# Constants of GpSimd made after the first kernel factors, and the last output tile stored in quarters

### What is the reference?

```python
x = x + _L0(x, ...)      # a long convolution (length 1024) with a computed kernel K, plus u*D, then a length mask
x = x + _L1(x, ids)      # einsum('bsi,boi->bso', x, weight[ids]): one 1024x1024 weight per sequence, of 16
x = x + _L2(x, ids)      # the same with other weights and ids
x = x + _L3(x, ids)      # gated MLP, 1024 -> 2752 -> 1024, with low-rank additions (LoRA) by sequence
# K of L0, per channel h:
dtA = A * dt[:, None]
Ct = Cc * (jnp.exp(dtA) - 1.0) / A
P = dtA[:, :, None] * jnp.arange(length)
K = 2.0 * jnp.einsum('hn,hnl->hl', Ct, jnp.exp(P)).real
```

### What does the change do?

GpSimd makes nine of its constants as before, then gathers the inner LoRA factors of the first eight sequences, waits until VectorE has made the first group's factors (`ge_ready`), and only then makes the others (`tri`, `seqs`, `steps`, `spare`, the spare part of X, `ident`); the other eight gathers follow. In the last stage, the first two banks of `d3` are added to the tile by an own operation before the last side panel is cut, the other two after it. The last tile is stored in four transfers of two blocks (before: four, two, two). The functions from `picked` to `down_loads` move with it unchanged; they are left out of the diff here.

```diff
@@ -418,6 +418,7 @@
         resid_in = [sem(f"resid_in{j}") for j in range(2)]
         y_out = sem("y_out")
         last_out = sem("last_out")
+        half_taken = sem("half_taken")
 
         block = ctx.enter_context(nc.Block())
         KBANK = 6
@@ -707,11 +708,13 @@
                     load_projection(1, 1)
 
             end = (NST - 1) * NTAKE
-            for k, (ready, o, width) in enumerate(((10, 0, 4), (12, 4, 2), (14, 6, 2))):
-                mine = slice(o, o + width)
+            sp.wait_ge(half_taken, 1)
+            sp.dma_start(out[NTILE - 1, :, :, 0:2], resid[1][:, :, 0:2]).then_inc(last_out, 16)
+            for ready, o in ((10, 2), (12, 4), (14, 6)):
+                mine = slice(o, o + 2)
                 sp.wait_ge(taken, end + ready)
                 sp.dma_start(out[NTILE - 1, :, :, mine], resid[1][:, :, mine]).then_inc(last_out, 16)
-            sp.wait_ge(last_out, 48)
+            sp.wait_ge(last_out, 64)
 
 
         @block.gpsimd
@@ -733,6 +736,77 @@
                 pool.memset(quarter[NS:P, i:i + 1], lower).then_inc(consts, 1)
             pool.wait_ge(consts, 9)
...
+            for s in range(SEQ // 2):
+                gather_inner(0, s, slice(0, SPLIT))
+
+
+            pool.wait_ge(ge_ready, 1)
             pool.memset(tri[:], 1.0).then_inc(consts, 1)
             pool.iota(seqs[:], pattern=[[1, B]], base=0, channel_multiplier=0,
                       allow_small_or_imprecise_dtypes=True).then_inc(consts, 1)
@@ -747,77 +821,11 @@
             pool.affine_select(out=tri[:], in_=tri[:], compare_op=ALU.is_ge, fill=0.0, base=-1,
                                pattern=[[1, B], [-1, B]], channel_multiplier=0).then_inc(consts, 1)
 
...
             pool.memset(ident[:], 0.0).then_inc(ident_set, 1)
             pool.wait_ge(ident_set, 1)
             pool.affine_select(out=ident[:], in_=ident[:], compare_op=ALU.not_equal, fill=1.0, base=0,
                                pattern=[[-1, P]], channel_multiplier=1).then_inc(ident_set, 1)
-            for s in range(SEQ):
+            for s in range(SEQ // 2, SEQ):
                 gather_inner(0, s, slice(0, SPLIT))
             for s in range(SEQ):
                 pool.wait_ge(conv_done, 2 * s + 1)
@@ -2006,10 +2014,20 @@
                 if n == 39:
                     dve.wait_ge(taken, st * NTAKE + 4)
                     take_carry(st, 3, 1, 1)
-                if n == NSIDE - 1:
+                if n == NSIDE - 1 and st < NST - 1:
                     dve.wait_ge(panel_done, sides(st, SIDE_AT["l22"]))
                     dve.wait_ge(taken, st * NTAKE + 7)
                     take(st, "d3", 0, 1)
+                elif n == NSIDE - 1:
+                    take(st, "d3", 0, 1, range(2, 4))
+
+            def take_first_half(st):
+
+                dve.wait_ge(panel_done, sides(st, SIDE_AT["l22"]))
+                dve.wait_ge(taken, st * NTAKE + 7)
+                base = BANKS["d3"]
+                rows = resid[1][:, :, 0:2]
+                add(rows, ps[:, base:base + 2].rearrange("p o (b h) -> p b o h", h=H), rows).then_inc(half_taken, 1)
 
             def take_last(st):
 
@@ -2141,6 +2159,8 @@
                     whole = n < NSIDE - 1 and n + 1 not in AFTER_SHORT
                     if whole:
                         add_side(st, n + 1)
+                    if st == NST - 1 and n == NSIDE - 1:
+                        take_first_half(st)
                     panel_lo(st, n)
                     if whole:
                         add_row(st, n + 1)
```

More of the change, by code:

```diff
@@ L734, in _ @@
             pool.wait_ge(consts, 9)
[L736 to L748, removed]
             def picked(st, s):
@@ L814, in down_loads @@
                         load_rows(st + 1, part)
+            for s in range(SEQ // 2):
+                gather_inner(0, s, slice(0, SPLIT))
+            pool.wait_ge(ge_ready, 1)
+            pool.memset(tri[:], 1.0).then_inc(consts, 1)
+            pool.iota(seqs[:], pattern=[[1, B]], base=0, channel_multiplier=0,
+                      allow_small_or_imprecise_dtypes=True).then_inc(consts, 1)
+            pool.iota(steps[:], pattern=[[1, STEPS]], base=0, channel_multiplier=0,
+                      allow_small_or_imprecise_dtypes=True).then_inc(consts, 1)
+            for k in range(2):
+                pool.iota(spare[:, k].rearrange("l (t u) -> l t u", u=2), pattern=[[0, STEPS // 2], [k, 2]],
+                          base=B + 2 * (1 - k), channel_multiplier=0,
+                          allow_small_or_imprecise_dtypes=True).then_inc(consts, 1)
+            pool.memset(X[:, B:B + SPARE], 0.0).then_inc(consts, 1)
+            pool.wait_ge(consts, 15)
+            pool.affine_select(out=tri[:], in_=tri[:], compare_op=ALU.is_ge, fill=0.0, base=-1,
+                               pattern=[[1, B], [-1, B]], channel_multiplier=0).then_inc(consts, 1)
             pool.memset(ident[:], 0.0).then_inc(ident_set, 1)
```

### What does the profiler show before the change?

How to read it: one execution, slowest core, us unless ns; L and a number is a source line. 1 busy time by engine, 2 the same in 40 slices (tenths; PEclk the granted TensorE clock), 3 DMA queues, 4 the chain that set the end, 5 groups by cost and what they waited for, 6 DMA issues and landing times.

```text
span 2097.3 us, 33689 instructions
## 1 busy us (share of the span) xinstructions
PE 2027.4 (97%) x10192; PEld 1726.6 (82%) x10192; DVE 1756.3 (84%) x2203; ACT 989.9 (47%) x1255; POOL 135.0 (6%) x229
## 2 busy tenths in 40 slices
PE   2999999999999999999999989999999999999998
PEld 2998888878888788888888878888888888887887
DVE  8796999999999988887887778879788787867787
ACT  2222888878886443333433434453343433433332
POOL 3100000000001222210000110010000000000000
PEclk9999999999999999999999999999999999999999
DMA  6997999989998657653344986645333343377565
GB/s 246 346 333 281 351 365 360 357 330 345 370 350 321 172 171 202 183 143 98 100 109 143 347 252 211 207 138 131 92 107 104 96 111 91 101 239 277 197 206 182
DMA packets 246432, 459.51 MB, mean 219 GB/s; under 512 B 110502, under 2 KB 113766, under 8 KB 226662
## 3 DMA queue, kind: packets, MB, share of 16 engines
q1 hardware_dynamic: 229250, 416.03, 58.7%
q0 software_dynamic: 14944, 42.50, 6.7%
q10 hardware_dynamic: 2180, 0.26, 0.1%
HBM read 418.56 MB, written 63.73 MB: 230 GB/s over the span
## 4 chain that ended last, share of the span: by engine, by line
PE 87%; DVE 7%; issue 2%; DMA 1%; ACT 1%; DVEq 0%; POOL 0%; SPq 0%; ACTq 0%
PE ps L2289 19%; PE ps L2290 18%; PE ps L2291 18%; PE ps L2211 6%; PE ps L2212 6%; PE ps L2213 6%; PE ps L2183 5%; PE ps L2368 2%; PE ps L2367 2%; PE ps L2220 2%; PE ps L2404 1%; PE ps L2405 1%; DMA wraw<-in_wd 1%; DVE tmp L1648 1%; DVE opl L1642 1%
## 5 line engine op out<-in xcount | busy, mean ns | idle before, releaser
L2289 PE MATMUL ps<-rows,oph 128*128 128x512 f32 x1196 | 467.8, 391 | 1.1 <-DVE opl L1642 0.6
L2290 PE MATMUL ps<-rows,oph 128*128 128x512 f32 x1196 | 467.5, 391 | 0.0
L2291 PE MATMUL ps<-rows,opl 128*128 128x512 f32 x1196 | 465.8, 389 | 0.0
L1550 DVE TENSOR_TENSOR part<-W,part 128x2048 fp32r<-128x2048 f32 x152 | 343.7, 2288 | 11.1 <-ACT part L902 10.2
L1645 DVE TENSOR_TENSOR tmp<-ps,tmp 128x512 f32<-128x512 f32 (+2 forms) x344 | 242.9, 707 | 106.1 <-PE ps L2368 60.9
L902 ACT ACTIVATE part<-W 128x2048 fp32r<-128x2048 f32 x152 | 290.8, 1916 | 80.7 <-DMA W<-in_w 56.9
L2291 PEld LDWEIGHTS ps<-rows,opl 128*128 128x128 f32 x1196 | 224.8, 188 | 47.4
L2289 PEld LDWEIGHTS ps<-rows,oph 128*128 128x128 f32 x1196 | 225.2, 188 | 45.2 <-DVE opl L1642 1.9
L2289 PE MATMUL ps<-th,wdh 128*128 128x512 f32 (+1 forms) x656 | 251.5, 383 | 8.9 <-DVE tl L1642 5.0
L2290 PEld LDWEIGHTS ps<-rows,oph 128*128 128x128 f32 x1196 | 225.2, 188 | 41.8
L2291 PE MATMUL ps<-th,wdl 128*128 128x512 f32 (+1 forms) x656 | 250.8, 382 | 0.0
(11 more groups left out here) (246 smaller groups left out, 3024.8 us busy)
## 6 DMA issues: line engine op xcount, KB each, us to landing
W<-in_w SPq DMA_DIRECT2D x152, 1024.0 KB, 6.8
raw<-in_wgu SPq DMA_DIRECT2D x168, 256.0 KB, 2.8
traw<-kept_acts SPq DMA_DIRECT2D x78, 512.0 KB, 4.6
wraw<-in_wd SPq DMA_DIRECT2D x70, 512.0 KB
toep<-kpad SPq DMA_DIRECT2D x32, 1024.0 KB, 8.9
lraw<-picked_b SPq DMA_DIRECT2D x88, 256.0 KB, 4.0
kept_acts<-tmp SPq DMA_DIRECT2D x84, 256.0 KB, 2.4
urev<-in_urev SPq DMA_DIRECT2D x32, 256.0 KB, 6.7
```

The lines of the kernel that those rows point to most:

```text
L1550: V.tensor_tensor(out=wl[c][:], in0=W[:, c], in1=wh[c][:].bitcast(F32), op=ALU.subtract).then_inc(w_lo, 1)
L2289: mm(to, lhsT=wh, rhs=mh, start=start, stop=False)
L2290: mm(to, lhsT=wh, rhs=ml, start=False, stop=False)
L2291: return mm(to, lhsT=wl, rhs=mh, start=False, stop=stop)
```

### How fast was the old version?

| | |
|---|---|
| median of 3 runs | 2101.79 us (2097.7 to 2103.27) |
| profiled execution, own time | 2098.91 us |
| its span | 2097.3 us |
| TensorE busy | 2027.4 us, 97% |
| VectorE busy | 1756.3 us, 84% |
| ScalarE busy | 989.9 us, 47% |
| GpSimd busy | 135.0 us, 6% |
| granted TensorE clock, mean | 0.996 |

### What happened to the run time?

New time over old: 0.9965, so close to no change.

| | before | after |
|---|---|---|
| median | 2101.01 us (2097.7 to 2103.27, 5 runs) | 2092.42 us (2090.88 to 2094.64, 5 runs) |
| ratio, 95% interval | | 0.9965 (0.9951 to 0.9978) |
| span of the profiled execution | 2097.3 us | 2090.8 us |
| its mean granted TensorE clock | 0.996 | 0.998 |
| TensorE, VectorE busy | 2027.4, 1756.3 us | 2025.7, 1753.2 us |

The change is faster by 8.6 us by the medians, by 7.4 us (4.6 to 10.3) by the ratio. The same program measured again beside the first experiments, in 12 runs, had 2096.02 us against 2100.23 us of before in 29: ratio 0.9977 (0.9965 to 0.9988), 4.8 us (2.5 to 7.4). The two intervals overlap. The mean granted clock counts the whole span, the last stores too, behind TensorE's last matmul: 3.1 us at half clock lie there in the trace of before and none in that of after. They lengthen nothing, as TensorE has no work left then.

What follows compares the result with a forecast made beforehand. VectorE's chain of small operations was taken to bound the start, and the last stores on full DMA engines the end. Gains of 2.3 and 1.6 us sum to 3.9 us, giving 2097.9 us, range 2094 to 2102.

Steps and rivals of the forecast that it cites:

- the two gains: 2.3 us at the start from VectorE no longer held up by GpSimd, 1.6 us at the end from earlier stores.
- VectorE's chain at the start: Before the first factors: GpSimd's memset and select hold up VectorE's small operations; moving them gives about 3.3 us.
- the collision at the new place: Beside the second group's factors: moved constants hold up VectorE, costing up to 2.0 us beyond its idle; taken as 1.0.
- The end: Last stage's stores: first quarter added about 2.3 us earlier, so 512 KB leaves ahead at about 333 GB/s; gives 1.6 us.
- TensorE's clock: No term in the sum; the forecast only noted that its time lies inside the earlier runs' scatter, 2097.7 to 2103.3 us.
- The way to the slower side: Moved constants hold up the second group's wider operations by 6 us or so beyond the idle: 2103.5 us; slower chance 0.04.

Runs made afterwards that it cites:

- the first experiments: Against the kernel before (2100.23 us): only GpSimd's constants moved, 2096.97 us; only the last stage changed, 2097.66 us; each in 11 runs.

### Why was the prediction right about the two gains and wrong about the time?

Forecast were 3.9 us less than before, at 2097.9 us within 2094 to 2102. Measured were 2092.42 us, 8.6 us less by the medians and 7.4 (4.6 to 10.3) by the ratio, and outside the range. The two gains that the prediction named came, together about 4.8 us. What the range left out is how much TensorE's half clock differs between executions.

**The main cause of the gain: VectorE's chain at the start is no longer held by GpSimd. Right.** The prediction read a 2x32 operation of 2.91 us that ends with GpSimd's memset, and one of 0.88 us during GpSimd's select, as hold-ups worth 3.3 us (2.91 - 0.17 + 0.65 is 3.39). After, they last 0.17 and 0.23 us and the first product of factors begins 3.5 us earlier, the first convolution 3.2 us. With the memset of 128x1536 alone run at the start, the operation lasted 1.38 us and ended 0.03 us after the memset; with all constants put back (last stage's change alone) it was 2.91 us again. The lead was 1.9 us at 1000 us of the kernel before and 3.05 us at 1918.85. It is the leads that show this part: with only the constants moved the kernel took 1.5 us less by the ratio, but anything from 3.4 less to 0.2 more fits. The Trainium skill says the same on its page "SBUF — State Buffer", section "Who interferes with whom": the two engines share one pair of ports, the one that issues first has it for its whole instruction and the other stands still, and it names tensor_scalar and cast among those that can take part. The trace agrees on who waits, and the wait goes on through several GpSimd instructions in a row: begun 0.01 us after the first memset, the operation of 2.91 us ends 0.03 us after the last.

**A term that was one number and is not: the collision at the new place, taken as 1.0 us.** The prediction expected the moved constants about 31 us later, where they hold up the second group's factors by up to 2.0 us beyond the 1.39 us in which VectorE had idled before, and took half of that. In the first trace of after it was zero: D was added to the second group at 46.79 us instead of 50.04, and the whole lead passed. There the constants began at 37.47 us, 35 us later, beside products of two tensors (0.42 us each with and without the memset), one cast that was held for 0.3 us, and 1.3 us of waiting for `tri`, all within VectorE's idle time. In another execution of the same program they began at 34.30 us beside tensor_scalar operations, two of these took 3.12 and 1.37 us instead of 0.49 and 0.43, D was added at 48.62 us and 1.9 us of the lead were lost, nearly the whole 2.0. With only GpSimd's constants moved, behind the same eight gathers, they began at 38.90 us, a cast of 0.17 us was held for 2.06, and VectorE was ready for D 1.4 us later than in the first trace. So the price was right, and the term lies between 0 and about 2 us, by when the gathers end; 1.0 is near the middle of these three. With the constants after six gathers they began at 28.6 us, the second group came 1.0 us later, and D was added at 46.50 us with nothing lost. Beside the first group's chain there is no idle time to take it up: after one gather the first product began 2.6 us later. The Trainium skill's same page and section tells the forms apart: two inputs from SBUF collide only with a GpSimd instruction that reads SBUF. The trace agrees: a tensor_tensor was held 1.35 us by the select, which reads, and not by the memset.

**The end, taken as 1.6 us: near it, 1.8 us.** The first quarter's store is issued 5.05 us before the last take ends, the first store of before 2.67 us: 2.38 us earlier, where the prediction had about 2.3. From the last take's end to the end of the span it takes 4.43 us instead of 6.24, and every profiled kernel with the change in the last stage has between 4.42 and 4.43. The difference of 0.57 us is the rate, which was misjudged: the four stores moved 286 GB/s and not 333, in packets of 512 bytes (two blocks of 64 values) where the first half had gone in packets of 1 KB. As the DMA engines were full from the first store almost to the end, this is lost in full. With this change alone the kernel took 2.3 us less (0.4 to 4.2).

**The step that failed: TensorE's clock, which the sum put at nothing.** With the two parts as the first trace has them, 3.05 and 1.8 us in place of 2.3 and 1.6, the sum gives 2096.9 us, still inside the range. What lay outside is the rest. In the two first traces 4.8 of the 6.5 us between the spans are the two parts, known to about 1 us. The other 1.5 to 1.7 us is one stretch of 3.4 us at 1.2 GHz, at 1920 us of before, in which TensorE starts 11 matmuls instead of 17; the trace of after has none there. Such stretches differ between executions of one program: another profiled execution of the changed kernel had 23.9 us of them instead of 10.2, and a span of 2098.0 us instead of 2090.8.

Of the 8.6 us between the medians, the repetition with more runs gives 4.2 (2096.02 us in 12 runs against 2100.23 in 29; by the ratio 4.8, 2.5 to 7.4, with the forecast of 3.9 inside). Another 0.8 is that the five runs of before in the first comparison had a median above that of the 29. The last 3.6 lie between two medians of one and the same changed program. Its mean granted clock was 0.9972 in the five executions of the first comparison and 0.9959 in the twelve; my estimate of what this costs is at most 0.0013 of 2095 us, 2.7 us. The remaining microsecond is open: the collision, which costs from 0 to 2 us, may be in it, and whether the chip has a part was not tested. So a steady effect near 5 us, 0.2%, is shown, and that it came from the two named places; that the rest of the 8.6 us was mostly the draw of the clock is the reading that fits, and it rests on few executions. The prediction took the scatter of before from three runs (5.6 us wide) and left it out on the side of the changed kernel, which alone spread over 13 us in 12 runs.

The way to the slower side did not come in any run. Its price was also added up wrongly: with 6 us of hold-up beyond the idle time, 3.3 us won at the start and 1.6 at the end it is 2102.9 us and not 2103.5.

### What carries over to other kernels?

Where a small VectorE operation at a kernel's start takes microseconds, look at what GpSimd does beside it: memsets and selects that nobody needs yet can cost VectorE their whole length, and they are free beside products of two tensors (memsets) or in VectorE's idle time. A wait on a semaphore orders them, but not their place beside VectorE's work: if gathers of changing length stand ahead of them, the collision comes in some executions and not in others. A last tile leaves earlier when the part that is done first is added and stored by itself, but only the time from the last addition to the end can be won, and where the transfers are then full without a break, smaller packets give part of it back (0.57 of 2.38 us here). And a difference of 0.2 to 0.4% is judged from leads between like instructions of two traces, with the stretches at half clock taken out, before a single median is believed; a range for it needs the scatter of both kernels.

### What did the runs show of the hardware that was not expected?

- GpSimd's memset and VectorE's tensor_tensor ran side by side (0.42 and 0.67 us, as alone), while the select held a tensor_tensor for 1.35 instead of 0.29 us. It goes the other way too: beside VectorE's tensor_tensor of 128x256 at 40.45 us the select took 1.55 us instead of 1.25.
- A held VectorE operation waited through several GpSimd instructions in a row: 3.12 us for a tensor_scalar of 0.49 us, through a memset, iotas and a memset.
- GpSimd issued its eighth gather at 33.15 us in one execution and at 36.32 in another of the same program.
- With the DMA engines full, the last stores moved 333 GB/s in packets of 1 KB and 283 to 291 GB/s in packets of 512 bytes.
- The same Toeplitz transfer took from 6.2 to 8.8 us from issue to the first matmul on it.
- Stretches at half clock came after TensorE had been little busy (0.78 of 3.5 us, 1.15 of 3, 1.66 of 3.4), but not always: with 1.24 of 3 us the clock stayed at full.
